# Fixed steps for GpSimd's side work in a fused attention and mixture-of-experts kernel

## The diff under test

The second layer norm, the context split, the placings and the scatters of GpSimd go to fixed steps of a batch's sixteen; scatters take every odd step instead of every 1.9th; three of the four output projections and the logits move by one to three steps; the groups of sorted batches are 24 and 8 instead of 26 and 6.

```diff
-GROUP_BATCHES = (26, 6)
+GROUP_BATCHES = (24, 8)
...
-    CM_STEP, CS_STEP = 1, 3
+    CM_STEP, CS_STEPS = 1, (2, 6)
...
-    WO_STEPS = (14, H, H + 6, H + 8)
+    WO_STEPS = (15, H + 1, H + 7, H + 8)
 
-    BN2_STEPS, AG2_STEP, XN2_STEP, XN_OUT_STEP, RT_STEP, LG_STEP, LT_STEP = (10, 11), 12, 13, 0, 2, 7, 8
+    BN2_STEPS, AG2_STEP, XN2_STEPS, XN_OUT_STEP, RT_STEP, LG_STEP, LT_STEP = (10, 11), 12, (14, H), 0, 2, 4, 8
...
-    PLACES = 2
+    PLACES, PLACE_STEPS = 2, (1, 3, 5, 7, 8, 9, 10, 11, 13, 15)
     place_at = {}
     for s in range(EARLY_SETS):
+        at = [g for g in range(RANKS_AT[s] + 1, RANKS_AT[s] + 2 * H) if g % H in PLACE_STEPS]
         for k in range(router.PLACE_STEPS):
-            place_at.setdefault(RANKS_AT[s] + 1 + k // PLACES, []).append((s, k))
-
-    SCATTER_STEPS = 1.9
-    scatter_at, step = {}, 0.0
+            place_at.setdefault(at[k // PLACES], []).append((s, k))
+    placed_by = [max(g for g, ks in place_at.items() if (s, router.PLACE_STEPS - 1) in ks) for s in range(EARLY_SETS)]
+
+    scatter_at, step = {}, 1
     for b in range(EARLY_SETS * SET_BATCHES):
-        step = max(step, RANKS_AT[b // SET_BATCHES] + 2 + (router.PLACE_STEPS - 1) // PLACES)
-        if step + SCATTER_STEPS * BATCH_TILES * TOPK >= G:
+        step = max(step, placed_by[b // SET_BATCHES] + 2) | 1
+        if step + 2 * BATCH_TILES * TOPK > G + 1:
             break
         for n in range(BATCH_TILES * TOPK):
-            scatter_at[int(step)] = (b, n // TOPK, n % TOPK)
-            step += SCATTER_STEPS
+            scatter_at[step] = (b, n // TOPK, n % TOPK)
+            step += 2
...
-    TABLE_AT = RANKS_AT[FIRST_SET[1] - 1] + 4 + (router.PLACE_STEPS - 1) // PLACES
+    TABLE_AT = placed_by[FIRST_SET[1] - 1] + 3
...
-            def split_context(b):
+            def split_context(b, part):
+                hi, lo = cT[b % 2]
+                if part:
+                    pool.wait_ge(s_chi, b + 1)
+                    pool.tensor_tensor(lo[:, :, :], c_in.tile(b)[:, :, :], f32(hi[:, :, :]), ALU.subtract).then_inc(s_clo, 1)
+                    return
...
-            def apply_norm2(b):
-                pool.wait_ge(s_rstd2, b + 1)
-                if b >= 2:
-                    pool.wait_ge(shared.s_xnout[b % 2], DMA * (b // 2))
-                    pool.wait_ge(s_pj, number[("rT", b - 2)] + 1)
-                for t in range(NT):
+            def apply_norm2(b, t):
+                if t == 0:
+                    pool.wait_ge(s_rstd2, b + 1)
+                    if b >= 2:
+                        pool.wait_ge(shared.s_xnout[b % 2], DMA * (b // 2))
+                        pool.wait_ge(s_pj, number[("rT", b - 2)] + 1)
+                if t < NT:
                     pool.tensor_scalar(xn2[b % 2][:, t, :], x_in.tile(b)[:, t, :], mv2[:, t, 0:1], rstd2[:, t:t + 1],
                                        ALU.subtract, ALU.mult).then_inc(s_xn2, 1)
...
-                if h == CS_STEP and b + 1 < B:
-                    split_context(b + 1)
+                if h in CS_STEPS and b + 1 < B:
+                    split_context(b + 1, CS_STEPS.index(h))
...
-                if h == XN2_STEP and 0 <= b - 1 < EARLY:
-                    apply_norm2(b - 1)
+                for t, at in enumerate(XN2_STEPS):
+                    n, late = divmod(g - at, H)
+                    if late == 0 and 0 <= n - 1 < EARLY:
+                        apply_norm2(n - 1, t)
+                    elif g == G - 1 and late + 1 == H and n + 1 == EARLY:
+                        apply_norm2(EARLY - 1, t)
```

More of the change, by code:

```diff
@@ L818, in split_context @@
                 c_in.wait(pool, b)
-                hi, lo = cT[b % 2]
                 pool.tensor_copy(hi[:, :, :], c_in.tile(b)[:, :, :]).then_inc(s_chi, 1)
-                pool.wait_ge(s_chi, b + 1)
-                pool.tensor_tensor(lo[:, :, :], c_in.tile(b)[:, :, :], f32(hi[:, :, :]), ALU.subtract).then_inc(s_clo, 1)
             def att_lo(pair):
@@ L861, in _ @@
             inverse_std(0)
-            split_context(0)
+            for part in range(2):
+                split_context(0, part)
             for g in range(G):
```

## The computation

```python
x = x + xattn(layernorm(x), ctx, ctx, mask, Wq, Wk, Wv, Wo, 16)   # softmax(q k' + mask) v, then Wo
x = x + ffn(layernorm(x), gate_w, gate_b, w13, w2, w13_s, w2_s)
# ffn: scores = sigmoid(xt @ gate_w.T); idx = top 4 of scores + gate_b
#      w = 2.5 * scores[idx] / sum(scores[idx])
#      y = sum over the 4 of w_e * (silu(gate_e) * up_e) @ w2_e.T, plus the shared expert
```

## Baseline

| what | value |
|---|---|
| time, median of 3 | 2161.92 us (2160.06 to 2162.97) |
| profiled execution | 2162.37 us |
| its span | 2160.6 us |
| TensorE busy | 2033.7 us (94%) |
| VectorE busy | 1854.9 us (86%) |
| ScalarE busy | 1664.1 us (77%) |
| GpSimd busy | 1530.5 us (71%) |

### Profiler output for the unedited kernel

The page is one execution under the profiler, slowest core; times in us unless marked ns, Lnnn a source line. Parts: engine busy times, 40 slices in busy tenths (PEclk is TensorE's granted clock), DMA queues, the critical chain, the costliest instruction groups (busy, mean ns, idle before and its releaser), DMA issues. The chain is left out here.

```text
span 2160.6 us, 57672 instructions
## 1 busy us (share of the span) xinstructions
PE 2033.7 (94%) x16164; PEld 1958.3 (91%) x16164; DVE 1854.9 (86%) x6148; ACT 1664.1 (77%) x4763; POOL 1530.5 (71%) x2552
## 2 busy tenths in 40 slices
PE   7999999999999999999999999999969999999994
PEld 6999999999999999999999999989868988999994
DVE  7999998989899999989899998989976577767766
ACT  6988988888888888888888888888855545555552
POOL 4555678787878888787878888787745666555536
PEclk9999999999999999999999999999989999999997
DMA  7777777877777777756566665655657788778765
GB/s 205 190 181 185 199 207 195 215 204 209 203 207 208 217 203 197 199 160 167 158 169 168 163 162 158 170 152 160 193 172 261 262 275 277 271 262 272 262 238 190
DMA packets 252737, 439.99 MB, mean 204 GB/s; under 512 B 35601, under 2 KB 145681, under 8 KB 252433
## 3 DMA queue, kind: packets, MB, share of 16 engines
q1 hardware_dynamic: 227856, 369.17, 60.6%
q0 software_dynamic: 24576, 67.14, 9.9%
HBM read 133.40 MB, written 135.00 MB: 124 GB/s over the span
## 5 line engine op out<-in xcount | busy, mean ns | idle before, releaser
L878 POOL TENSOR_SCALAR E<-E,rinv 128x256 f32<-128x256 f32 x1024 | 481.5, 481 | 273.5 <-DVE rinv L1206 259.8
L1071 ACT ACTIVATE E<-E,negmax 128x256 f32<-128x256 f32 x1024 | 508.7, 502 | 1.6 <-DVE negmax L1231 1.6
L1231 DVE CUSTOM_DVE_ANT_0 E<-pS,m_in 128x256 f32<-128x256 f32 x1024 | 386.5, 414 | 19.4 <-PE pS L980 18.0
L1694 POOL DMA_INDIRECT block<-expert_rows,slot x256 | 249.2, 974 | 204.4 <-PE epY L117 79.2
L1250 DVE TENSOR_TENSOR PT_lo<-pT,PT_hi 128x512 fp32r<-128x512 f32 x512 | 350.2, 684 | 21.6 <-ACT PT_hi L1089 18.2
L1089 ACT ACTIVATE PT_hi<-pT 128x512 fp32r<-128x512 f32 x512 | 304.8, 595 | 13.3 <-PE pT L990 5.5
L990 PE MATMUL pT<-ident,E 128*128 128x128 f32 x2048 | 308.4, 273 | 5.8 <-POOL E L878 5.1
L1003 PE MATMUL pV<-PT_hi,V 128*128 128x256 f32 x1024 | 285.1, 300 | 7.2 <-DVE PT_lo L1250 7.0
L979 PE MATMUL pS<-qk_st 128*128 128x256 f32 x1024 | 270.9, 286 | 11.7 <-DMA qk_st<-qk_sp 11.7
L980 PE MATMUL pS<-qk_st,qk_sp 128*128 128x256 f32 x1024 | 267.3, 282 | 0.0
L1003 PE MATMUL pV<-PT_lo,V 128*128 128x256 f32 x1024 | 265.8, 281 | 0.0
(11 more groups left out here) (318 smaller groups left out, 6813.0 us busy)
## 6 DMA issues: line engine op xcount, KB each, us to landing
qk_st<-qk_sp SPq DMA_DIRECT2D x512, 192.0 KB
qk_st<-qk_sp SPq DMA_DIRECT2D x512, 128.0 KB
sorted_rows<-qk_st SPq DMA_DIRECT2D x144, 256.0 KB
xg<-sorted_rows SPq DMA_DIRECT2D x72, 512.0 KB
expert_rows<-block SPq DMA_DIRECT2D x72, 512.0 KB
x_in<-in_x SPq DMA_DIRECT2D x32, 256.0 KB
c_in<-in_ctxT SPq DMA_DIRECT2D x32, 256.0 KB
m_in<-in_mask SPq DMA_DIRECT2D x32, 256.0 KB
```

The source lines that it names most:

```text
L878: last = pool.tensor_scalar(e[:, t, :], e[:, t, :], rinv[:, r, t:t + 1], 1.0, ALU.mult, ALU.mult)
L1071: last = act.activation(E[r][:, t, :], E[r][:, t, :], ACT.Exp, bias=negmax[:, r, t:t + 1], scale=-1.0, accum_out=rowsum[:, r, t:t + 1])
L1231: last = dve.tensor_tensor_reduce(out=E[r][:, t, :], in0=pS[g % 2][:, t, :], in1=m_in.tile(b)[:, t, :], scale=-1.0, scalar=BIG, op0=ALU.ad ...
L1694: pool.indirect_dma_start(out=cbuf[n % NCB][:, j, :], out_offset=None, in_=expert_rows[g][0:units_filled(s) * S, :], in_offset=bass.Indire ...
```

## A guess before measuring

TensorE sets attention's pace, waiting where GpSimd falls behind: 8.6 + 3.3 = 11.9 us per 1000 over some 1255 us gives 15 us, idle time 12; taking 12, it predicted 2150 us, range 2137 to 2165.

## On the chip

The edit cost 2.0% of the run time.

The kernel became slower: 2204.66 us (median of 8 runs, 2198.67 to 2211.66) against 2161.18 us, a ratio of 1.020, 95% interval 1.0185 to 1.0215, or 43 us more.

A forecast was written before the change was run, and what follows sets the result against it.

The forecast's parts named there:

- Where the gain was to come from: In attention, TensorE's matmul waits for att_lo (8.6 us per 1000) and the softmax norm (3.3), where GpSimd has fallen behind.
- the predicted 12: Forecast gain in us over some 1255 us with scatters: 15 by waits, 12 by idle time, some returning as VectorE waits.
- Strongest way to slower: Second norm's second half ends just before TensorE transposes it; 0.8 us stall a batch, 30 batches, 24 us, 2174 us; slower 0.17.
- The sum: 8.6 + 3.3 = 11.9 us per 1000 of TensorE waits, over some 1255 us with scatters: 15 us, taken as 12.
- The first road: TensorE itself stalls 0.8 us a batch at its transposes of the second norm's second half; 30 batches cost 24 us.
- The prediction's own count: GpSimd's even steps: att_lo and at most one other piece, 743 + 958 + 1222 = 2.92 us; a step lasts about 3.03.
- No step should exceed its 3.03 us by much: GpSimd in attention: even steps hold att_lo and at most one other piece, 2.92 us; odd steps a scatter and a placing.
- The expert stage unchanged: The 24 and 8 split moves two dense units later and leaves the expert stage's end where it was: no change.

## Afterwards

### Why the prediction was wrong

A batch has sixteen steps, one for each head. The main cause of the slowdown is the second layer norm's second half. Placed in step 0 of the next batch, it ends on GpSimd after TensorE has reached the transposes of its rows, and SyncE's store of these rows, due in the same step, holds up the copies behind it. With the norm alone moved, in the kernel before, the time rose from 2152.42 to 2195.31 us, 2.1% (1.019 to 1.0224), as much as by the whole change. That run moved both halves; it is the trace that names the second, as TensorE's wait ends with it. The second cause is the logits (the router's scores) in a step that already holds two projections, the second of them a part of V: alone this move cost 0.95% (1.0075 to 1.0115). With the norm back in one step, the logits in a step with one other projection and all else as changed, the kernel took 0.9951 of the time before (0.9934 to 0.9967).

- **Where the gain was to come from** (GpSimd falling behind, so that TensorE waits for att_lo, the low part of the attention output, and for the softmax norm): right for att_lo only. With the two causes undone TensorE's waits for att_lo fell from 11.2 us in the whole run to 0.6, but those for the softmax norm went from 5.1 to 6.1. So the 11 us that this kernel gained (2162.24 to 2150.79) stand near the predicted 12 in part by luck. They are the gain of scatters, placings, context split, output projections and groups together, and of the logits one step earlier; these were not separated. In the changed kernel the waits for att_lo fell as well, to 1.4 us, but so they did in two slower kernels, with only the norm or only the logits moved (0.6 and 2.1): such a fall by itself shows no gain.
- **"Strongest way to slower", a stall of 0.8 us a batch on the second half of the norm, 24 us, at a chance of 0.17**: this is the step that failed. The sum put the stall at nothing, the chance was too low, and the move by itself cost 42.9 us. The first road was priced right: in the changed kernel TensorE waited for the norm 21.2 us in 27 waits, 0.79 us each. The prediction's own count pointed there: 2.92 us of work for GpSimd in an even step of 3.03, and the transposes two steps on. The second road was missed. The store waits for the norm in SyncE's queue, and the copies of queries and keys for the next scores wait behind it: in one batch a copy that was ready stood 3.7 us. TensorE's waits for these copies grew from 11.7 to 29.8 us over the run; in the kernel before with only the norm moved, to 42.4 us, more than its 25.0 us for the norm itself.
- **What the sum left out**: it has no term for the logits, and the products in the step they moved to were not counted. Three products take turns in two banks, so the third waits until VectorE has emptied the bank of the first: 1.08 us in a batch of the kernel in which only the logits were moved, where these waits grew from 10.6 to 28.9 us over the run.
- **"No step should exceed its 3.03 us by much"**: wrong for odd steps with placings. In one of the changed kernel seven placing instructions take 2.0 us, and with the softmax norm and a scatter the step lasts 4.3 us (780.08 to 784.37). In even steps the low part of the context split, 1279 ns, is a larger piece than the norm's 1222 that it counted. Neither cost much there: TensorE's waits for the softmax norm came to 1.7 us in the whole run.
- **The expert stage unchanged**: right in the main, 515.4 us from the first to the last of the sorted rows' transposes before and 513.7 after; the end behind them took 2.7 us more.
- **The longest new wait misleads**: in the changed kernel GpSimd waited 87.9 us for the context, four times what TensorE waited for the norm. With the context split two steps later that wait was gone, and the ratio fell only from 1.020 to 1.0175, by intervals that meet. GpSimd had slack to give: its idle time before the softmax norm fell from 273.5 us to 223.2 in the changed kernel. SyncE's wait for the norm, 109.1 us from 400 to 1400 us, is no measure of the loss either, as its waits for queries and keys fell from 375.8 to 303.0 us in the same stretch.
- **The parts do not add**: 2.1% and 0.95% alone, and 2.0% together with a gain of 0.5% in the rest. The causes hide each other. With the norm back alone, TensorE's waits for VectorE to empty a bank rose from 17.1 us to 36.7 over the run; with the norm's store alone later, to 37.1. That a late TensorE gives VectorE time to free the bank fits these numbers; no run tests it by itself.

### What to carry to other kernels

When work on a helper engine is moved to a later fixed step, list every reader of its result with the step in which it reads, and include the queue that issues DMAs: a store that waits for the result holds every copy behind it. When a product on TensorE is moved, count the products in its new step against the banks they share. And of new waits, first undo the one on the engine that sets the pace, not the longest.

### What was not expected of the hardware

VectorE took longer for as many instructions: its busy time rose from 1854.9 to 1894.7 us for 6148 in both. One kind, whose step did not change, has 9.1 us of it: the 64 instructions of the first norm (128x256, line 1144), 30.6 us before and 39.7 after. In the stretch from 100 to 1550 us their median is 406 ns before and 424 after, their mean 446 and 593, and the longest grew from 955 to 1980 ns. In the changed kernel, VectorE and then GpSimd at that longest one (timelines):

```profile
785.58 1.98 DVE L1144 TENSOR_SCALAR rows<-x_in,mv,rstd 128x256 f32<-128x256 f32 x1
787.48 0.41 DVE L1240 CUSTOM_DVE_ANT_0 E<-pS,m_in 128x256 f32<-128x256 f32 x1
```

```profile
785.12 0.93 POOL L883 TENSOR_SCALAR E<-E,rinv 128x256 f32<-128x256 f32 x2
786.03 1.26 POOL L820 TENSOR_TENSOR cT_lo<-c_in,cT_hi 128x512 fp32r<-128x512 f32 x1
787.28 1.06 POOL L883 TENSOR_SCALAR E<-E,rinv 128x256 f32<-128x256 f32 x2
```

It ends at 787.56 us, 0.27 us after GpSimd's context split, having run beside GpSimd instructions without a gap. The stretching goes with the other moves and not with the norm's: with only the norm moved the mean is 448 ns, with the two causes undone 534. Of these moves the context split is the likely one, as its low part now stands in step 6, where VectorE applies the first norm's first half; no run moves it alone. The kernel with the two causes undone also has VectorE busy longer, 1881.2 us, and is faster than the one before: the stretching is not what made the change slow.

The Trainium skill ("SBUF — State Buffer", section "SBUF: two separate sides") says that VectorE and GpSimd share one pair of ports by an exclusive lock, which the one that starts first holds for its whole instruction; on VectorE's side this holds for an instruction that runs in a mode of two ports or reads two tensors from SBUF. The 1.98 us beside back-to-back GpSimd work fit that; that this instruction ran in such a mode, no run here shows.
